# Written-out loops and bucket numbers read a group ahead, in a one-core graph network kernel

**Trace summary.** The page is one execution under the profiler, slowest core; times in us unless marked ns, Lnnn a source line. Parts: engine busy times, 40 slices in busy tenths (PEclk is TensorE's granted clock), DMA queues, the critical chain, the costliest instruction groups (busy, mean ns, idle before and its releaser), DMA issues. The chain is left out here.

```text
span 4788.8 us, 70744 instructions
## 1 busy us (share of the span) xinstructions
PE 3315.9 (69%) x17840; PEld 2584.3 (54%) x17841; DVE 2511.3 (52%) x7717; ACT 920.5 (19%) x2171; POOL 2152.3 (45%) x2212
## 2 busy tenths in 40 slices
PE   1755627666438997672976777776699999457695
PEld 0543314444338886441445666666567777457684
DVE  4457938888618887566345656665523333222001
ACT  0300000000014552210111111111033333034342
POOL 2756757777567772454725666665400000000102
PEclk7977759888659998555987777777699999678897
DMA  1100013333402222002332333338700000230112
GB/s 54 24 6 4 2 45 100 101 106 105 96 3 37 43 42 54 21 2 107 106 102 84 93 94 95 95 93 84 75 8 5 5 5 5 88 123 5 44 32 70
DMA packets 198691, 271.22 MB, mean 57 GB/s; under 512 B 75437, under 2 KB 159517, under 8 KB 197107
## 3 DMA queue, kind: packets, MB, share of 16 engines
q0 software_dynamic: 91392, 145.04, 15.2%
q1 hardware_dynamic: 107111, 124.13, 8.2%
HBM read 203.13 MB, written 65.82 MB: 56 GB/s over the span
## 5 line engine op out<-in xcount | busy, mean ns | idle before, releaser
L1706 POOL DMA_INDIRECT r_gath<-transformed,tab_c x576 | 549.5, 954 | 392.9 <-PE r_prod L1847 252.7
L224 POOL DMA_INDIRECT table_wc<-wc_rec,wc_addr x416 | 410.1, 986 | 375.9 <-issue 124.3
L1847 PE MATMUL r_prod<-r_hot,r_gath 128*128 128x125 f32 x2304 | 416.4, 345 | 193.2 <-DVE r_hot L1759 142.7
L224 POOL DMA_INDIRECT table_ka<-ka_rec,ka_addr x416 | 405.8, 975 | 245.8 <-issue 125.2
L531 POOL DMA_INDIRECT ag_gath<-support,ka_tab x448 | 426.5, 952 | 178.1 <-issue 135.7
L1847 PEld LDWEIGHTS r_prod<-r_hot,r_gath 128*128 128x128 f32 x2304 | 382.2, 253 | 226.9 <-DVEq L1774 122.4
L2420 POOL DMA_INDIRECT by_expert<-f_nodes,f_pos x25 | 29.6, 1183 | 957.5 <-DVE f_pos L2395 950.2
L1768 DVE TENSOR_TENSOR r_sT<-r_sT,r_prod 128x250 f32 x576 | 239.5, 416 | 355.3 <-issue 168.8
L683 PE MATMUL ag_prod<-ag_gath,ag_hot 128*125 128x256 f32 x896 | 283.7, 472 | 188.8 <-DMA ag_gath<-support,ka_tab 185.5
L1234 DVE SCALAR_TENSOR_TENSOR bm_acc<-bm_pen,b_ge,bm_acc 128x125 bf16 x1152 | 325.3, 345 | 44.0 <-DVE bm_acc L1234 15.1
L683 PEld LDWEIGHTS ag_prod<-ag_gath,ag_hot 128*125 128x125 f32 x896 | 196.3, 229 | 265.8 <-DMA ag_gath<-support,ka_tab 226.5
(11 more groups left out here) (547 smaller groups left out, 6328.4 us busy)
## 6 DMA issues: line engine op xcount, KB each, us to landing
transformed<-c_tr SPq DMA_DIRECT2D x75, 250.0 KB
expert_out<-bm_ys SPq DMA_DIRECT2D x100, 125.0 KB
r_gath<-transformed,tab_c POOLq DMA_INDIRECT x576, 2.8
f_wd<-in_L_ffn_Wd_dram SPq DMA_DIRECT2D x8, 1024.0 KB
ag_gath<-support,ka_tab POOLq DMA_INDIRECT x448
table_ka<-ka_rec,ka_addr POOLq DMA_INDIRECT x416
table_wc<-wc_rec,wc_addr POOLq DMA_INDIRECT x416, 3.3
e_y_head<-expert_out SPq DMA_DIRECT2D x1, 6500.0 KB
```

The source lines that it names most:

```text
L224: nc.gpsimd.indirect_dma_start(self.table, bass.IndirectOffsetOnAxis(ap=self.addr[:, c:c + 1], axis=0), self.rec[:, c, :], None).then_inc( ...
L1706: nc.gpsimd.indirect_dma_start(gath[:, b, t % G, :], None, source, bass.IndirectOffsetOnAxis(ap=tab[:, t, 0:1], axis=0)).then_inc(gathered ...
L1847: ins = nc.tensor.matmul(prod[g % 2][:, j, h * P:(h + 1) * P], gath[:, b, j, h * 128:(h + 1) * 128], hot[:, b, j, :], start=True, stop=True)
```

**Timings so far.**

| what | before |
|---|---|
| time, median of 3 runs | 4787.1 us (4783.8 to 4789.5) |
| profiled execution, span | 4788.8 us |
| TensorE matmul busy | 3315.9 us (69%) |
| VectorE busy | 2511.3 us (52%) |
| ScalarE busy | 920.5 us (19%) |
| GpSimd busy | 2152.3 us (45%) |
| mean granted TensorE clock | 0.804 |
| relation aggregation, first gather to last addition | 2518.6 to 3463 us |

**Reference program.**

```python
# linear attention (both layers; layer 0 shown)
q = elu(q) + 1.0; k = elu(k) + 1.0
attn = einsum('bhnd,bhde->bhne', q, context) * D_inv[..., None]
...
# layer 1: relation aggregation, 6 relations
msgs = transformed[edge_types, src]
agg = zeros((N_REL, num_nodes, D_OUT)).at[edge_types, dst].add(msgs)
# layer 1: relation attention, for each node over its 6 relations, 4 heads
scores = einsum('nrhd,nshd->nhrs', q, k) / sqrt(hd)
attn = einsum('nhrs,nshd->nrhd', softmax(scores), v)
out = (attended.mean(axis=1) + x) @ proj_w.T + proj_b
...
# layer 1: experts, one of 8 chosen for each node
H = gelu(xf @ W1 + b1)
probs = softmax(H @ Wg + bg)
out = where(assign == e, probs[:, e:e+1] * (H @ Wd[e] + bd[e]), 0)
```

**Patch.** Every loop named in the diff becomes a Python `range`, so that its body is emitted once per iteration with constant addresses and constant semaphore targets. `in_pairs` serves the relation output, the expert logits and the expert outputs. In the relation aggregation the bucket numbers of the next group are loaded ahead of the wait and the additions of the present one; they were loaded at the head of their own group.

```diff
@@ linear_attention
-            with pe.Fori(0, NT - 1) as t:
+            for t in range(0, NT - 1):
                 tile(t, False)
...
-            with act.Fori(0, NT) as t:
+            for t in range(0, NT):
...
-            with dve.Fori(0, NT - 1) as t:
+            for t in range(0, NT - 1):
@@ aggregate_and_mix
-            with sp.Fori(0, rounds) as r:
+            for r in range(0, rounds):
                 fetch(r + 1)
                 store(r)
...
-            with act.Fori(0, rounds) as r:
+            for r in range(0, rounds):
...
+            ahead = [tile_numbers(nc, "vector", so.tb, 0, G)]
+
             def add_group(r, g, last):
-                numbers = tile_numbers(nc, "vector", so.tb, r * (GR * G) + g * G, G)
+                numbers = ahead.pop()
+                k = r * GR + g + 1
+                if k < rounds * GR:
+                    ahead.append(tile_numbers(nc, "vector", so.tb, k * G, G))
                 dve.wait_ge(used[g % NG], r * (GR // NG) + (g // NG + 2))
...
-            with dve.Fori(0, rounds - 1) as r:
+            for r in range(0, rounds - 1):
                 one_round(r, False)
...
-            with pe.Fori(0, rounds) as r:
+            for r in range(0, rounds):
@@ relation_attention
-            with pe.Fori(0, (NT - 1) // 3) as i:
+            for i in range(0, (NT - 1) // 3):
...
-            with act.Fori(0, (NT - 4) // 3) as i:
+            for i in range(0, (NT - 4) // 3):
...
-            with dve.Fori(0, NT - 1) as t:
+            for t in range(0, NT - 1):
...
-            with sp.Fori(0, NT) as t:
+            for t in range(0, NT):
@@ in_pairs
-    with eng.Fori(0, count // 2) as i:
+    for i in range(0, count // 2):
         for s in range(2):
             do(i * 2 + s, s, i)
```

**Forecast.** VectorE's own issue was taken to pace the relation aggregation, with no engine full. Savings of 103 us there, 8 us in relation attention and expert outputs and 7 us in linear attention sum to 118 us: 4669 us, range 4605 to 4725.

**Outcome.** The kernel now needs 1.2% less time.

The changed kernel takes 4732.2 us, the median of 3 runs (4726.5 to 4732.8), against 4787.1 us before: 54.9 us less, a ratio of 0.9882 with a 95% interval of 0.986 to 0.9905. The forecast was 4669 us and its range ended at 4725 us.

What follows compares the result with a forecast made beforehand.

Steps and rivals of the forecast that it cites:

- VectorE sets the aggregation's pace through its own issue, though it isn't full: Relation aggregation: VectorE, busy 22.4 us a round, idles 14.8 us ahead of the sT addition, at least 7.0 us from issue.
- The load shortens from 0.53 to 0.34 us once its address is constant: Bucket-number load ahead of each of 288 aggregation groups: written out, it loses at least 0.19 us a group.
- Reading a group ahead lets the rest of the load overlap, if the sequencer runs on past it: Aggregation groups: overlap of the load's remainder, within the 0.36 us a group taken as saved, 4.3 us a round.
- The register work of 0.05 us and some more a group: Aggregation groups: written out, each loses 0.05 us of register work at the load and some for semaphore targets.
- 24 rounds gain: Relation aggregation: 4.3 us saved in each of 24 rounds, 103 us in all.
- GpSimd is the next bound, at 30.8 us a round: Aggregation: 24 gathers of 0.95 us plus 0.33 us pause need 30.8 us; rounds falling to 33.0 us come close.
- 8 us in relation attention and expert outputs, 7 us in linear attention: Outside the aggregation: little gain, 8 us for two stages with TensorE nearly full, 7 us for linear attention's serial chain.
- Late code fetches as the way to no gain: All engines fetch written-out code while gathers load the DMA engines, eating the saving, to about 4810 us; slower given 0.04.

**Why the prediction was wrong.**

The forecast named the place, the direction and the mechanism's first half, and missed the size: 118 us forecast, 54.9 us measured. The main cause of the measured gain is the register work, with the loop's branch, that fell away when the aggregation's loops were written out. VectorE's sequencer had paid for it on the path: a round of the aggregation fell from 37.4 to 35.3 us, and VectorE's idle time behind its own issue from 9.3 to 6.9 us of a round. With the aggregation alone changed the kernel took 52.9 us less than before, and with all loops written out but no read-ahead it took 4733.9 us against 4791.2 us. TensorE's and ScalarE's loops were written out together with VectorE's; that VectorE's are the ones that count is read from the waits, and no run changed them alone.

- **VectorE sets the aggregation's pace through its own issue, though it isn't full: right.** With the load moved under the running addition the written-out kernel took 4689.6 us, 44.3 us less than with the load at the head of its group. Written out and with neither loads nor address registers it took 4619.7 us against 4776.7 us for the kernel before.
- **The load shortens from 0.53 to 0.34 us once its address is constant: wrong.** It took 0.528 us before and 0.527 us after. The shorter loads of another stage were read as an effect of written-out code, though they also read four numbers of another table; two things differed and one was taken as the cause. The expert outputs' loads of one number, which went from a loop to written-out code, took 0.305 us before and 0.302 us after. The shorter load was 0.19 of the forecast's 0.36 us a group.
- **Reading a group ahead lets the rest of the load overlap, if the sequencer runs on past it: wrong.** It doesn't run on, so where the numbers are used is of no account; what counts is what the engine has queued while the load runs. The load stood behind the wait for the last addition, when nothing was queued. With the read-ahead undone the kernel took 4733.9 us against 4732.2 us with it. The Trainium skill, Perfetto Trace Analysis, Per-engine timelines, says that a sequencer-only instruction ends before the sequencer takes the next, while a VectorE instruction frees it as soon as it lies in the wait queue. The traces agree: at the boundary the next register operation starts 0.05 us after the load's end, no other instruction of VectorE's sequencer starts during any of the changed kernel's 288 loads, and in the kernel with the load moved the load runs beside the 0.42 us addition.
- **The register work of 0.05 us and some more a group: right in kind, and all that was saved.** At a boundary with nothing else in between it was 0.168 us. Over a round it came to 2.1 us (37.4 to 35.3 us), where the forecast had 4.3 us a round with the load's share: 0.63 us of it at the turn of the round, where the loop's branch fell away too, and little or nothing at some of the other boundaries.
- **24 rounds gain: too many.** The last four take 38.8 to 43.3 us before and 41.1 to 43.0 us after, 166.6 and 168.6 us in sum. There the gathers land late, and they bind in both kernels; even without loads these four took 162.8 us. 2.1 us in 20 rounds is the stage's 42 us.
- **GpSimd is the next bound, at 30.8 us a round: right.** Without loads a round took 30.1 us. The pause of 0.33 us between gathers was a little long, as it took in the engine's start of the stage: 129.4 us in 420 pauses are 0.31 us.
- **8 us in relation attention and expert outputs, 7 us in linear attention: 22 and 1.5 us.** The expert outputs lost 13.2 us and the relation attention 8.7 us, more than half of which also went in the run that left its loops as they were. TensorE was busy 96 and 97% of these stages, and that was read as leaving less than there was. Linear attention is a chain whose arithmetic on VectorE stayed: its 1.72 us reciprocal alone is a third of a tile of 5.1 us.
- **Late code fetches as the way to no gain: not seen.** The instruction queues moved 3.72 MB after and 2.05 MB before, and of the written-out stages only the expert logits moved up, from 136.5 to 136.8 us. The Trainium skill, Runtime: NRT & Kernel Launch, Instruction fetch mechanics, says that crossing a code block of 16 KiB is mostly hidden; the traces agree as far as these stage times tell.

The code queues on the page before, then after:

```profile
q8 instruction: 62, 1.02, 0.1%
q14 instruction: 126, 1.03, 0.1%
```

```profile
q8 instruction: 140, 2.29, 0.2%
q14 instruction: 175, 1.43, 0.1%
```

**What to carry to other kernels.**

A register load is hidden by what its engine has queued at that moment, not by how late its result is used: place it right behind long work is issued and ahead of the wait for that work. Here moving it so gave 44.3 us, while reading it a group ahead in the old place gave nothing. When a shorter duration is borrowed from another stage, check that only the one thing differs, and count rounds by what binds each of them.

**What the runs showed of the hardware.**

**The length of a register load isn't in step with its count of numbers.** On VectorE a load of one number took 0.31 us and of two 0.53 us from the same table, but one of four, from another table in a written-out stage, 0.34 us. Why was not tried.

**A loop's branch costs more than its own duration.** In the aggregation's loop on VectorE the branch took 0.06 us, and in 21 of 23 rounds the next instruction of the sequencer started 0.23 us after its end; behind the last branch, which ended the loop, it was 0.04 us.

**Gathers slow down near the end of the table.** Time from issue to landing of the kernel before, from 3150 to 3200 us and from 3290 to 3320 us, with the DMA engines' share of busy time going from 0.32 to 0.90 while the bytes moved fall from 92 to 84 GB/s:

```profile
DMA to landing us min/median/max: 2.7/2.7/3.2
```

```profile
DMA to landing us min/median/max: 9.8/10.7/12.2
```

```profile
3150.00:3200.00 50.00, 35.02 (x196) 31.66 (x195) 31.17 (x92) 5.10 (x11) 31.29 (x34) 0.77 0.32 92
...
3300.00:3350.00 50.00, 33.64 (x176) 30.36 (x175) 27.21 (x77) 4.90 (x10) 26.01 (x28) 0.67 0.90 84
```

The table's unused entries are cleared to index 0 and its unused tiles lie at its end, so their 128 lanes would all read one row; that this is the cause was not tried.

**Fewer table loads on ScalarE.** In the expert outputs each loop body held two loads of 1.28 us; written out, one is left in the stage. First before, then after:

```profile
L2278 ACT ACT_TABLE_LOAD x15 | 19.2, 1283 | 0.3
L2284 ACT ACT_TABLE_LOAD x15 | 19.2, 1283 | 0.3
```

```profile
L2289 ACT ACT_TABLE_LOAD x1 | 1.3, 1283 | 0.0
```

What of that stage's 13.2 us comes from them and what from TensorE's register work was not separated. In the expert logits such loads went from 24 to 1 as well, and that stage stayed at 136.5 and 136.8 us.

**TensorE's granted clock rose a little as the rounds got shorter.** In the aggregation's middle its mean went from 0.77 to 0.81 of full speed, so between the levels of 1.2 and 2.4 GHz, and to 0.85 without loads; the product's matmul fell from 345 to 336 ns in the mean. What of the round's 2.1 us this gave was not separated.
